# Eight weight slots, blocked products, and a shorter VectorE list in a fused attention and int8 feed-forward kernel

## The chip, the cores and the metric

The kernel runs on one Trainium2 chip, on all 8 of its cores. The tokens are split: each core computes 128 rows of the 1,024 output rows, and each core reads all the feed-forward weights and the whole context of its batch. No core talks to another. The metric is the device time of the slowest core in microseconds (us). Time before: 146.15 us, the median of 3 runs (145.85 to 147.25).

## What is computed

For x of (2, 512, 1024) and ctx of (2, 1024, 1024), in float32, cut to what matters:

```python
def fake_quant(x, scale, zp):                  # 0..255
    return (clip(round(x / scale + zp), 0, 255) - zp) * scale

x = x + fake_quant(layernorm(x), s1, z1) @ fake_quant(ctx, s2, z2)

y = layernorm(x)
y = y * rsqrt(mean(y * y) + 1e-6) * rmsnorm_weight
q, s     = int8 of y, one scale per row:  s = max(max|y| / 127, 1e-8)
Wgq, wsg = int8 of Wg (2752, 1024), one scale per row;  Wuq, wsu of Wu the same
gate = (q @ Wgq.T) * s * wsg.T
up   = (q @ Wuq.T) * s * wsu.T
h = silu(gate) * up
q2, s2   = int8 of h, one scale per row
Wdq, wsd = int8 of Wd (1024, 2752), one scale per row
x = x + (q2 @ Wdq.T) * s2 * wsd.T
```

The weights arrive as float32 and are quantised in the kernel, so every core takes the absolute maximum of each weight row, rounds the row to int8, turns it with TensorE and multiplies.

## The kernel before

**Tiles.** Gate and up weights come in IT = 22 tiles (w0 to w21, the last of 64 rows) of 128 rows, each holding the gate row and the up row of 1,024 floats side by side (1 MB a tile). Four tiles make a chunk of 512 columns of the hidden layer; there are NCH = 6 chunks (0 to 5), the last of 192 columns. The down weights come in KD = 8 tiles (d0 to d7) of 128 rows of 2,752 floats (1.4 MB a tile).

**A w tile's way.** SyncE (SP) issues its load into one of WS = 6 slots (`load_w`). VectorE (DVE) takes both absolute maxima (`w_max`, line 473; a pad constant beside each row does the clamp to 1e-8) and inverts them, mostly for a pair of tiles at once (`w_invert`, line 480). GpSimd (POOL) rounds the two halves to int8 (`round_w`, line 289). TensorE (PE) turns them into the PSUM buffer `tp` of three slots (`turn_w`, line 663). ScalarE (ACT) copies them out as bf16 (`empty_w`, line 327) into `w_words`. When four tiles are there, TensorE multiplies the chunk by q (`project`, line 732): eight gate matmuls and eight up matmuls, spread over the turns of the next four tiles, four a tile. A slot is free when its tile is rounded: `load_w(i)` waits for the rounding of tile i - 6. All 22 loads stand in SP's queue ahead of the down tiles.

**A chunk's way.** The row scales are turned into a row vector (`fill_rows`, line 691) and read by ScalarE (`read_rows`, line 347). VectorE multiplies the gate by its scales (`gate`, line 490), ScalarE takes the silu (`silu`, line 363), GpSimd multiplies by the up scales (`weigh_silu`, line 295), VectorE makes h (`hidden`, line 498). VectorE's list places gate(c) after w_max(4c + 9) and hidden(c) after w_max(4c + 13), as far as there are w tiles.

**A down tile's way.** The d tiles are loaded over the parts of `w_words` whose turned weights have been multiplied (`up_mm`). VectorE takes the maximum (`d_max`, line 571) into `d_part`, which also holds a constant, and a second small reduction over the two (`d_clamp`, line 576) gives the clamped maximum; then the inversion (`d_invert`, line 580). GpSimd rounds in two parts (`round_d`, line 302), TensorE turns them (`turn_d`), ScalarE copies them out (`empty_d`), and TensorE multiplies (`down`, line 749). The last tile, d7, is loaded and reduced in quarters (line 631); VectorE rounds and copies its part 0 (lines 639 and 645), GpSimd and ScalarE its part 1.

**The hidden layer's maximum.** Two reductions over h (`hidden_max`, line 503), of 2,048 and 704 columns, stand in VectorE's list after the first three down tiles. Then come the scale (`hidden_scale`), ScalarE's rounding of h (line 423), its turn (`q2T`) and the first down product.

**The end.** Output columns leave in three groups (512, 384 and 128 columns). `finish(n)` on VectorE scales a group out of PSUM (line 594) and adds x (line 597), and SP stores it (line 261).

The program's lists are written out by hand: each engine runs its instructions in order, and waits on semaphores.

## Time and profile before

| | |
|---|---|
| median of 3 runs | 146.15 us |
| the profiled execution | 146.98 us, span of its slowest core 144.8 us |
| spans of the 8 cores | 142.1 to 144.8 us |
| granted TensorE clock | 0.82 to 0.87 of full speed |
| VectorE busy | 104.8 us (72%) |
| ScalarE busy | 95.6 us (66%) |
| GpSimd busy | 86.5 us (60%) |
| TensorE matmuls | 78.7 us (54%) |
| DMA | 39.19 MB, mean 271 GB/s |

The shares of busy time are means over stages that are limited by different things: the attention until about 38 us, the w tiles until about 98 us, the down tiles until about 135 us, and the end. The profile shows core 0, the slowest. Times are counted from the start of its span. Loads of the three kinds follow one another in one queue, and "landing" is the time from issue until the last byte is there.

### The profile page before, as it was taken

To read this page: it belongs to the slowest core of one execution; us is meant where nothing else is said; L and a number is where in the kernel's file an instruction comes from. 1 tells how busy PE (TensorE), PEld (TensorE's weight loads), DVE (VectorE), ACT (ScalarE), POOL (GpSimd) and SP (SyncE) were. 2 spreads that over 40 slices of the span, in tenths; PEclk is the share of its full clock that TensorE was granted. 3 is DMA by queue.
4 is the path that set the end of the run, shared out by engine and by line. 5 is a ranking of instruction groups with operands and counts; after the bars stand their busy time and mean duration, and the time that the engine had idled before them with its cause. 6 is when DMAs were issued, how large, how long until landed. Compare 5 with 4: busy or idle time off the path is not lost.

```text
span 144.8 us, 2221 instructions; the slowest of 8 cores (142.1 to 144.8 us)
## 1 busy us (share of the span) xinstructions
PE 78.7 (54%) x655; PEld 51.9 (36%) x655; DVE 104.8 (72%) x120; ACT 95.6 (66%) x85; POOL 86.5 (60%) x87
## 2 busy tenths in 40 slices
PE   0050593641034199766483946588927117987980
PEld 0040231220012065433252523444516015976970
DVE  0072060287899999868993997399999999999691
ACT  4037956565825468999675749298627769699750
POOL 3002569541056589969668783997498706888500
PEclk9999999996555559999997799689995555699997
DMA  2899999999997979999999999999999999400022
GB/s 71 196 294 317 355 337 317 317 344 339 358 333 222 294 263 292 321 303 301 349 346 324 328 337 281 273 414 283 303 353 328 322 359 316 181 6 5 0 75 72
DMA packets 5994, 39.19 MB, mean 271 GB/s; under 512 B 800, under 2 KB 1056, under 8 KB 1824
## 3 DMA queue, kind: packets, MB, share of 16 engines
q1 hardware_dynamic: 5840, 39.06, 83.0%
q8 instruction: 5, 0.08, 0.2%
q14 instruction: 5, 0.04, 0.2%
q10 hardware_dynamic: 144, 0.01, 0.1%
HBM read 38.54 MB, written 0.52 MB: 270 GB/s over the span
## 4 chain that ended last, share of the span: by engine, by line
DMA 31%; DVE 26%; issue 12%; ACT 9%; PE 9%; POOL 7%; SPq 2%; DVEq 1%; POOLq 0%; ACTq 0%
DMA w_words<-ctx 14%; DMA w_words<-w_down 11%; DVE w_amax L473 10%; DMA w_slots<-w_gate_up 7%; DVE d_part L571 6%; POOL w_int L289 5%; ACT wdT L327 4%; PE y_acc L749 3%; PE tp L663 2%; DVE h_max L503 2%; ACT w_slots L423 2%; ACT q2T L327 2%; DVE h L498 1%; DVE wdT L645 1%; PE gu L732 1%
## 5 line engine op out<-in xcount | busy, mean ns | idle before, releaser
L473 DVE TENSOR_REDUCE w_amax<-w_slots 128x2 f32<-128x2050 f32 (+1 forms) x16 | 36.4, 2286 | 18.2 <-DMA w_slots<-w_gate_up 18.2
L327 ACT ACTIVATE w_words<-tp 128x2048 bf16<-128x2048 int8 (+1 forms) x22 | 40.2, 1837 | 14.2 <-PE tp L663 14.2
L289 POOL TENSOR_SCALAR w_int<-w_slots,w_inv 128x1024 int8<-128x1024 f32 (+1 forms) x32 | 35.2, 1118 | 17.9 <-DVE w_inv L480 17.9
L663 PE MATMUL tp<-ident,w_int 128*128 128x128 f16 (+1 forms) x176 | 18.3, 236 | 25.3 <-POOL w_int L289 25.3
L302 POOL TENSOR_SCALAR w_slots<-w_words,d_inv 128x1216 int8<-128x1216 f32 (+1 forms) x15 | 21.7, 1453 | 11.8 <-PE tp L663 6.4
L663 PEld LDWEIGHTS tp<-ident,w_int 128*128 128x128 f16 (+1 forms) x176 | 12.1, 104 | 35.9 <-issue 34.1
L571 DVE TENSOR_REDUCE d_part<-w_words 128x1 f32<-128x2752 f32 x7 | 21.1, 3015 | 0.0
L327 ACT ACTIVATE wdT<-tp 128x1536 bf16<-128x1536 int8 (+2 forms) x15 | 18.7, 1329 | 1.9 <-PE tp L663 1.9
L281 POOL TENSOR_SCALAR wdT<-wdT 128x1024 bf16<-128x1024 uint8 x8 | 8.3, 1044 | 14.3 <-ACT wdT L341 14.1
L289 POOL TENSOR_SCALAR w_int<-wdT,w_inv 128x1024 int8<-128x1024 f32 x12 | 13.2, 1116 | 5.4 <-DVE w_inv L480 5.4
L473 DVE TENSOR_REDUCE w_amax<-wdT 128x2 f32<-128x2050 f32 x6 | 13.6, 2286 | 2.7 <-DMA wdT<-w_gate_up 2.7
L663 PE MATMUL tp<-ident,w_slots 128*128 128x128 f16 (+1 forms) x99 | 10.2, 265 | 9.4 <-ACT w_slots L423 6.6
L347 ACT ACTIVATE w_rows<-row_ps 128x512 f32<-128x512 f32 (+3 forms) x15 | 8.0, 533 | 9.2 <-PE row_ps L691 7.9
L732 PE MATMUL gu<-w_words,qT 128*128 128x512 bf16 x48 | 13.5, 415 | 0.0
L663 PEld LDWEIGHTS tp<-ident,w_slots 128*128 128x128 f16 (+1 forms) x99 | 8.4, 123 | 11.1 <-issue 11.0
L341 ACT ACTIVATE wdT<-w_words,prm,cst 128x1024 uint8<-128x1024 f32 x8 | 9.7, 1232 | 4.1 <-DMA w_words<-ctx 4.1
L732 PE MATMUL y_acc<-w_words,qT 128*128 128x512 bf16 (+1 forms) x48 | 10.5, 350 | 2.8 <-DVE h L498 2.7
L749 PE MATMUL y_acc<-wdT,q2T 128*128 128x128 bf16 (+1 forms) x154 | 10.7, 232 | 0.5 <-ACT q2T L327 0.5
L749 PEld LDWEIGHTS y_acc<-wdT,q2T 128*128 128x128 bf16 (+1 forms) x154 | 9.9, 104 | 0.7 <-issue 0.7
L691 PE MATMUL row_ps<-ident,w_amax 128*128 128x128 f32 (+1 forms) x44 | 8.5, 317 | 0.2 <-issue 0.2
L711 PE MATMUL gu<-wdT,ones 128*128 128x512 bf16 x16 | 5.8, 447 | 3.7 <-POOL wdT L281 3.6
L663 PE MATMUL tp<-ident,wdT 128*128 128x128 f16 x8 | 1.2, 299 | 11.2 <-ACT wdT L400 6.4
(94 smaller groups left out, 100.8 us busy)
## 6 DMA issues: line engine op xcount, KB each, us to landing
w_slots<-w_gate_up SPq DMA_DIRECT2D x15, 1024.0 KB, 12.6
w_words<-w_down SPq DMA_DIRECT2D x7, 1376.0 KB, 19.7
wdT<-w_gate_up SPq DMA_DIRECT2D x6, 1024.0 KB, 11.9
w_words<-ctx SPq DMA_DIRECT2D x4, 1024.0 KB, 14.9
w_words<-w_down SPq DMA_DIRECT2D x4, 344.0 KB, 16.8
x_t<-x SPq DMA_DIRECT2D x1, 512.0 KB, 6.0
w_slots<-w_gate_up SPq DMA_DIRECT2D x1, 512.0 KB, 13.1
out<-yw SPq DMA_DIRECT2D x1, 256.0 KB, 2.0
```

Of the source, the lines that this page charges most:

```text
L281: pool.tensor_scalar(ctx_q[:, k, :], ctx_int[:, k % CI, :], -CENTRE, 1.0, ALU.add, ALU.mult)\
L289: pool.tensor_scalar(w_int[0:rows(i), i % WQ, n * D:(n + 1) * D], w_floats(i)[:, n * D:(n + 1) * D], w_inv[0:rows(i), i, n:n + 1], Q_MAX7, ...
L302: pool.tensor_scalar(d_int[:, j % 2, part_cols(g)], d_stage[j][:, part_cols(g)], d_inv[:, j:j + 1], Q_MAX7, ALU.mult, ALU.mult).then_inc(d ...
L327: nc.scalar.activation(dst, turned(n, blocks, width, dt), ACT.Copy, bias=bias).then_inc(tp_emptied, 1)
L341: nc.scalar.activation(ctx_int[:, k % CI, :], ctx_pair[k // 2][:, k % 2 * D:(k % 2 + 1) * D], ACT.Identity, bias=prm[:, 3:4], scale=cst[:, ...
L347: nc.scalar.activation(dst, row_ps[:, 0:dst.shape[1]], ACT.Copy, scale=1.0 / Q_MAX7).then_inc(row_read, 1)
L473: nc.vector.tensor_reduce(w_amax[0:rows(i), i, :], with_pads, AX_X, ALU.max, apply_absolute_value=True).then_inc(w_maxed, 1)
L571: nc.vector.tensor_reduce(d_part[:, j, 0:1], d_stage[j], AX_X, ALU.max, apply_absolute_value=True).then_inc(d_maxed, 1)
L663: last = nc.tensor.transpose(tp[0:cols, n % TPS, b * P:b * P + part], words[:, at:at + cols], ident16[0:part, 0:part])
L691: last = nc.tensor.transpose(row_ps[:, b * P:b * P + part], column.to_broadcast([part, P]), ident32[0:part, 0:part])
L732: ins = nc.tensor.matmul(gate_up[c][:, n, 0:cols], qT[:, k, :], wT[c][:, n, k, :], start=(k == 0), stop=(k == KD - 1))
L749: last = nc.tensor.matmul(y, q2T[0:pair_rows(k), k, :], wdT[0:pair_rows(k), k, j * P:(j + 1) * P], start=(k == 0), stop=(k == 2 * IB - 1))
```

## The change

It has six parts.

1. **Eight slots.** WS goes from 6 to 8. The two new slots lie in a region that holds the quantised context and the first part of a norm vector until the attention is done, so `load_w(6)` now waits for the attention's products (`attn_mm`) and `load_w(7)` for `yw_made` (line 541), with all later loads behind them. From w8 on, load i waits for the rounding of tile i - 8. VectorE writes the pads of the two slots (two memsets) before w2.
2. **Blocked products.** TensorE does the eight gate matmuls of chunk c in one go after turning tile 4c + 4, and the eight up matmuls after tile 4c + 5.
3. **Places in the lists.** VectorE: gate(c) after w_max(4c + 8), hidden(c) after w_max(4c + 11), and a maximum over each of chunks 0, 1 and 2 one tile later. Left for the down stage is one maximum over chunks 3 to 5 (1,216 columns). hidden(3) and hidden(4) come one down tile earlier. ScalarE: silu(c) after tile 4c + 6. GpSimd: the weighing after tile 4c + 8.
4. **Constants between the down tiles.** Each d tile is staged at a pitch of 2,753 floats, with a constant in the gap (two GpSimd memsets, which wait for `up_mm`), and one reduction over 2,753 elements replaces `d_max` and `d_clamp` for d0 to d6.
5. **Two last parts.** d7 is loaded and reduced in halves instead of quarters.
6. **First output group.** ScalarE reads its scales before the last down tile's predecessor is copied out, copies the 512 columns out of PSUM with the scale s2, and GpSimd multiplies and adds x. `finish(0)` leaves VectorE. TensorE turns part 0 of d7 ahead of the second group's row fill instead of behind it.

The core of the diff:

```diff
-    WS = 6
+    WS = 8
-        w_words = sb("w_words", [P, KD * I], F32)
+        w_words = sb("w_words", [P, KD * (I + 1)], F32)
-        d_stage = [w_words[:, j * I:(j + 1) * I] for j in range(KD)]
+        d_stage = [w_words[:, j * (I + 1):j * (I + 1) + I] for j in range(KD)]
+        d_padded = [w_words[:, j * (I + 1):(j + 1) * (I + 1)] for j in range(KD)]
+        freed_slots = early[:, 0:2 * SLOT].rearrange("p (s w) -> p s w", s=2)
...
                 if i >= WS:
                     sp.wait_ge(w_rounded, 2 * (i - WS) + 2)
+                elif i == WS - 2:
+                    sp.wait_ge(attn_mm, 2)
+                elif i == WS - 1:
+                    sp.wait_ge(yw_made, 1)
...
-                    for n in range(4):
+                    for n in range(2):
...
+                if i == IT - 3:
+                    pool.wait_ge(up_mm, last_chunk_in(3) + 1)
+                    pool.memset(d_pads[:, 0:4, :], SCALE_MIN * Q_MAX7).then_inc(d_pads_set, 1)
+                if i >= WEIGH_AT and (i - WEIGH_AT) % PER == 0:
+                    weigh_silu((i - WEIGH_AT) // PER)
...
+            pool.wait_ge(y_copied, 1)
+            pool.wait_ge(row_read, row_no["d", 0] + 1)
+            pool.tensor_tensor(y_buf[:, first], y_buf[:, first], d_rows[:, first], ALU.mult)
+            pool.wait_ge(first_scaled, 1)
+            pool.tensor_tensor(y_buf[:, first], y_buf[:, first], x_t[:, first], ALU.add)
...
+                if j == LAST - 2:
+                    act.wait_ge(h_made, NCH - 1)
+                    read_rows(("d", 0), d_rows[:, 0:PER * P])
+            act.wait_ge(down_mm, PER)
+            nc.scalar.activation(y_buf[:, 0:PER * P], y_flat[:, 0:PER * P], ACT.Copy, scale=s2[:, 0:1])
...
+                if i >= GATE_AT and (i - GATE_AT) % PER == 0:
+                    gate((i - GATE_AT) // PER)
+                if i >= HIDDEN_AT and (i - HIDDEN_AT) % PER == 0:
+                    hidden((i - HIDDEN_AT) // PER)
+                if i > HIDDEN_AT and (i - HIDDEN_AT) % PER == 1:
+                    hidden_max(c, c, c + 1)
...
-                nc.vector.tensor_reduce(d_part[:, j, 0:1], d_stage[j], AX_X, ALU.max,
-            def d_clamp(j0, j1):
+                dve.wait_ge(d_pads_set, 1 if j < 4 else 2)
+                nc.vector.tensor_reduce(d_amax[:, j:j + 1], d_padded[j], AX_X, ALU.max,
...
-            finish(0)
...
+            for i in range(PER, IT):
+                turn_w(i)
+                c = i // PER - 1
+                if i % PER in (0, 1):
+                    fill_w_rows(c, i % PER)
+                    for k in range(KD):
+                        project(c, i % PER, k)
...
+            turn_d_part(LAST, 0)
             fill_d_rows(1)
-            turn_d(LAST)
+            turn_d_part(LAST, 1)
```

## Rows read from the trace of the kernel before

**Rows 1.** The page's 40 slices of 3.62 us: DMA busy tenths, GB/s.

```profile
DMA  2899999999997979999999999999999999400022
GB/s 71 196 294 317 355 337 317 317 344 339 358 333 222 294 263 292 321 303 301 349 346 324 328 337 281 273 414 283 303 353 328 322 359 316 181 6 5 0 75 72
```

**Rows 2.** Stretches: length, busy us of five engines, granted clock, DMA share, GB/s.

```profile
35.00:39.00 4.00, 0.00 (x0) 0.00 (x0) 3.48 (x8) 3.39 (x5) 0.00 (x0) 0.50 1.01 348
43.00:46.00 3.00, 1.35 (x10) 0.69 (x8) 2.90 (x4) 1.63 (x1) 2.72 (x3) 0.50 0.66 175
46.00:50.00 4.00, 0.79 (x7) 0.58 (x8) 3.90 (x3) 2.12 (x2) 1.51 (x3) 0.50 1.00 307
50.00:54.00 4.00, 3.49 (x18) 2.07 (x17) 3.90 (x4) 2.37 (x2) 3.37 (x4) 0.50 0.77 272
54.00:58.00 4.00, 3.63 (x33) 2.35 (x30) 3.90 (x4) 3.02 (x3) 4.00 (x5) 0.98 1.03 299
```

**Rows 3.** Timeline of SP: start, us, line, load, count.

```profile
23.05 23.39 SPq L235 DMA_DIRECT2D w_slots<-w_gate_up  x4
```

**Rows 4.** The chain that ended last, merged: start, us, what.

```profile
82.98 15.50 DMA w_words<-w_down
```

**Rows 5.** Timeline of VectorE to the w stage's end (idle before in brackets).

```profile
34.88 1.28 DVE L541 SCALAR_TENSOR_TENSOR yw<-x_t,less_mean,wdT 128x1024 f32<-128x1024 f32 x1 [0.18 <-DVE less_mean L538]
...
48.22 4.48 DVE L473 TENSOR_REDUCE w_amax<-w_slots 128x2 f32<-128x2050 f32 x2
...
52.91 4.48 DVE L473 TENSOR_REDUCE w_amax<-w_slots 128x2 f32<-128x2050 f32 x2
...
92.97 2.29 DVE L473 TENSOR_REDUCE w_amax<-w_slots 128x2 f32<-128x2050 f32 x1 [2.72 <-DMA w_slots<-w_gate_up]
...
98.80 0.74 DVE L498 SCALAR_TENSOR_TENSOR h<-gu,s_act,g_buf 128x512 f32<-128x512 f32 x1
```

**Rows 6.** Timeline of VectorE, down stage.

```profile
99.46 3.01 DVE L571 TENSOR_REDUCE d_part<-w_words 128x1 f32<-128x2752 f32 x1
...
102.58 0.15 DVE L576 TENSOR_REDUCE d_amax<-d_part 128x1 f32<-128x2 f32 x1
102.84 0.16 DVE L580 RECIPROCAL d_inv<-d_amax 128x1 f32<-128x1 f32 x1
...
112.64 2.28 DVE L503 TENSOR_REDUCE h_max<-h 128x1 f32<-128x2048 f32 x1
...
115.34 0.89 DVE L503 TENSOR_REDUCE h_max<-h 128x1 f32<-128x704 f32 x1
...
127.41 3.02 DVE L571 TENSOR_REDUCE d_part<-w_words 128x1 f32<-128x2752 f32 x1
...
130.90 3.20 DVE L631 TENSOR_REDUCE d_part<-w_words 128x1 f32<-128x688 f32 x4
```

**Rows 7.** Timeline of ScalarE and GpSimd, from the rounding of h on.

```profile
117.11 2.77 ACT L423 ACTIVATE w_slots<-h,m 128x1536 int8<-128x1536 f32 x2 [2.21 <-DVE m L586]
...
125.95 10.10 ACT L327 ACTIVATE wdT<-tp 128x1536 bf16<-128x1536 int8 x8 [1.13 <-PE tp L663]
...
134.86 2.05 POOL L302 TENSOR_SCALAR w_slots<-w_words,d_inv 128x1216 int8<-128x1216 f32 x1 [0.87 <-DVE d_inv L580]
```

**Rows 8.** Timeline of VectorE and TensorE, the end.

```profile
136.64 0.75 DVE L594 SCALAR_TENSOR_TENSOR yw<-y_acc,s,w_rows 128x512 f32<-128x512 f32 x1 [0.80 <-ACT w_rows L347]
...
138.10 1.75 DVE L645 CAST wdT<-tp 128x1536 bf16<-128x1536 int8 x1
...
139.05 0.27 PE L691 MATMUL row_ps<-ident,d_amax 128*128 128x128 f32 x1
...
140.00 1.39 PE L749 MATMUL gu<-wdT,q2T 128*128 128x128 bf16 x22 [0.68 <-DVE wdT L645]
```

**Rows 9.** Groups by line on GpSimd: busy, mean ns, idle before.

```profile
L302 POOL TENSOR_SCALAR w_slots<-w_words,d_inv 128x1216 int8<-128x1216 f32 (+1 forms) x15 | 21.7, 1453 | 11.8 <-PE tp L663 6.4 <-ACT g_buf L363 2.7 <-DVE d_inv L580 2.7
...
L295 POOL TENSOR_TENSOR g_buf<-g_buf,w_rows 128x512 f32<-128x512 f32 (+1 forms) x6 | 6.9, 1152 | 0.0
```

More of the change, by code:

```diff
@@ L52, in build_program @@
     CTX_CHUNK = 3
-    HIDDEN_AT = 5
+    GATE_AT = 8
+    HIDDEN_AT = 11
+    SILU_AT = 6
+    WEIGH_AT = 8
     W_BEFORE_Q = 2
@@ L178, in build_program @@
         d_in = [sem(f"d_in{j}") for j in range(KD)]
-        d_last_in = [sem(f"d_last_in{n}") for n in range(4)]
+        d_last_in = [sem(f"d_last_in{n}") for n in range(2)]
         out_stored = sem("out_stored")
@@ L319, in _ @@
             round_d(LAST, 1)
+            first = slice(0, PER * P)
+            pool.wait_ge(y_copied, 1)
+            pool.wait_ge(row_read, row_no["d", 0] + 1)
+            pool.tensor_tensor(y_buf[:, first], y_buf[:, first], d_rows[:, first], ALU.mult).then_inc(first_scaled, 1)
+            pool.wait_ge(first_scaled, 1)
+            pool.tensor_tensor(y_buf[:, first], y_buf[:, first], x_t[:, first], ALU.add).then_inc(first_made, 1)
         @block.scalar
@@ L402, in _ @@
             for i in range(W_BEFORE_Q, IT):
-                c, r = i // PER - 1, i % PER
                 empty_w(i)
-                if i == IT - 1:
-                    silu(NCH - 3)
-                if r == 0:
-                    read_gate_rows(c)
-                if r == 1 and c >= 0:
-                    read_up_rows(c)
-                if r == 0 and 0 < c < NCH - 2:
-                    silu(c - 1)
+                if i >= PER and i % PER == 0:
+                    read_gate_rows(i // PER - 1)
+                if i >= PER and i % PER == 1:
+                    read_up_rows(i // PER - 1)
+                if i >= SILU_AT and (i - SILU_AT) % PER == 0:
+                    silu((i - SILU_AT) // PER)
             read_gate_rows(NCH - 1)
+            silu(4)
             read_up_rows(NCH - 1)
-            silu(NCH - 2)
-            silu(NCH - 1)
-            for j in range(Q2_AFTER + 1):
-                for g in range(len(parts)):
-                    empty_d(j, g)
+            silu(5)
+            empty_d(0, 0)
+            empty_d(0, 1)
+            empty_d(1, 0)
+            empty_d(1, 1)
             act.wait_ge(h_coef, 1)
@@ L555, in _ @@
             nc.vector.tensor_tensor(q_scale[:, :], inv, factor, ALU.mult).then_inc(q_coef, 1)
+            for col in (PAD - 1, PAD + 2 * D):
+                nc.vector.memset(freed_slots[:, :, col:col + 1], SCALE_MIN * Q_MAX7).then_inc(freed_pads_set, 1)
             for i in range(2, IT):
@@ L671, in turn_w, with turn_d_part @@
                      (w_rounded, 2 * i + 2, words[:, D // 2:D], D // 2))
+            def turn_d_part(j, g):
+                cols = part_cols(g)
+                words = d_int[:, j % 2, cols].bitcast(F16)
+                s, value = (d_rounded, j * len(parts) + g + 1) if j < LAST else (d_last_rounded[g], 1)
+                turn(("d", j, g), P, (s, value, words, (cols.stop - cols.start) // 2))
             def turn_d(j):
                 for g in range(len(parts)):
-                    cols = part_cols(g)
-                    words = d_int[:, j % 2, cols].bitcast(F16)
-                    s, value = (d_rounded, j * len(parts) + g + 1) if j < LAST else (d_last_rounded[g], 1)
-                    turn(("d", j, g), P, (s, value, words, (cols.stop - cols.start) // 2))
+                    turn_d_part(j, g)
             def turn_q2():
@@ L770, in _ @@
                 turn_w(i)
-            for c in range(NCH - 1):
-                among = chunk_tiles(c + 1)
-                steps = [(n, k) for n in range(2) for k in range(KD)]
-                for t, i in enumerate(among):
-                    turn_w(i)
-                    if t == 0:
-                        fill_w_rows(c, 0)
-                    if t == len(among) // 2:
-                        fill_w_rows(c, 1)
-                    for step in steps[t * len(steps) // len(among):(t + 1) * len(steps) // len(among)]:
-                        project(c, *step)
+            for i in range(PER, IT):
[5 more added lines that the diff above has]
+                        project(c, i % PER, k)
             for n in range(2):
```

70 lines of the change are left out of this document (33 added, 37 removed).

## The prediction

> **What bounds the kernel now.** I read the page's DMA rows first, then stretches by window, then each engine's timeline, and last the chain that ended last. The DMA rows show a stream that runs almost without a break to slice 34, so until about 126.5 us, at 317 to 358 GB/s where it is full, with a dip to 222, 294, 263 and 292 in slices 12 to 15 [rows 1]. In the windows the dip lies at 43 to 58 us, at 175, 307, 272 and 299 GB/s; two of its four windows have a DMA share of 0.66 and 0.77, against 348 GB/s and a full share at 35 to 39 us [rows 2]. SP's rows say why: w6 to w9 are issued over 23.39 us from 23.05 on, each when a slot has been rounded [rows 3]. VectorE is meanwhile busy without a gap (3.90 of 4.00 us [rows 2]): it had the attention's end to do (line 541 at 34.88 [rows 5]) and now works off the six slots.
>
> From about 60 us on VectorE waits for loads. The last full w tile, w20, starts at 92.97 after 2.72 us of idling [rows 5], and d0 lands at 82.98 + 15.50 = 98.48 [rows 4]. From 99.46 to 134.1 VectorE is the bound: reductions of 3.01 us, each followed by a clamp and an inversion, with no wait for a load [rows 6]. ScalarE is almost as full (eight copies back to back in 10.10 us [rows 7]). The end is a chain from d7's rounding over the turn, VectorE's copy at 138.10 and the last product at 140.00 [rows 8].
>
> **The change part by part**, against the profiled span of 144.8 us; that execution took 146.98 us, 0.83 more than the median of 146.15, so I move the median by the difference.
>
> *Eight slots.* The full rate is taken as 335 GB/s, between the 348 of rows 2 and the lower full slices of rows 1. The dip lacks 3 x 160 + 4 x 28 + 4 x 63 + 4 x 36 = 988 KB, or 2.9 us. With eight slots w7 is issued when line 541 is done, at 34.88 + 1.28 = 36.16 [rows 5], and w8 and w9 right behind it instead of by 46.4, and the dip is gone. w6 is issued later than now (after the attention's products instead of at 23.05), but by 36.2 only 10.45 MB have moved (the first ten slices of rows 1) of the 11.0 MB of x, ctx and w0 to w5, so the queue is not empty: no cost. Everything behind shifts by 2.9: w20 can start at 90.1, d0 lands at 95.6, the stream ends at 123.6.
>
> *Places in the lists.* Before d_max(0) stand w20, w21, gate(3) and now the maximum of chunk 2; hidden(2) has moved ahead of w20. From 90.1: 2.4 for w20 with its inversion, 0.65 for the gate, 0.6 for the maximum, 2.4 for w21, which gives 96.1, where 99.46 is measured [rows 6]: **3.4 us**, with d0 there. Can VectorE keep up? Two tiles take 52.91 - 48.22 = 4.69 [rows 5], so w6 to w21 take 37.5; four gates, three h products (0.74 each [rows 5], some 0.1 less in step) and three maxima of about 0.65 add 6.5. From 48.22, with 0.2 for the new pad memsets, that ends at 92.4: cover of 3.7 us, and the earliest that any DMA gain can reach.
>
> *Blocked products.* Eight matmuls in a row lie between turns. gate(c) is asked for four tiles later. At the clock of 0.50 of 46 to 54 us [rows 2] the first block can hold gate(0) back by up to 0.5 us, which the cover of 3.7 takes in. The later ones I cost at nothing for the same reason; without the cover each would be late by about that.
>
> *Constants between the down tiles.* Clamp to inversion is 102.84 - 102.58 = 0.26 [rows 6], seven times: **1.8 us**, six before d_max(6) and the seventh ahead of d7. The two memsets stand in GpSimd's queue behind w19 and before round_d(1, 0); their waits (chunk 2's and chunk 4's up products) are over by then.
>
> *The hidden maximum.* The two reductions of 2.28 and 0.89 [rows 6] fit 0.16 + 1.034 ns an element. One of 1,216 elements takes 1.42: with one step less, **1.7 us** saved, all ahead of the scale of h.
>
> *Two last parts.* Four take 3.20 [rows 6]; two of 1,376 elements take 2 x 1.58 by the same fit: nothing. The second half waits for a landing by 123.6, long over.
>
> *First group.* VectorE loses the step from 136.64 to 138.10 and a wait of 0.80 [rows 8]. But the copy needs part 0 turned, and TensorE turns it only after products 4 and 5, at about 137.4 on the old clock, so it ends at about 139.3. TensorE itself is ready for the last product at 139.05 + 0.27 = 139.32, where it starts at 140.00 [rows 8]. So **0.6 us** and no more. ScalarE gets a PSUM copy of 512 columns, and its row read of as many moves ahead of d6's copies; its copies of 1,536 and 1,280 columns take 1.26 each [rows 7], so I take 0.6 for either (bounds 0.4 and 1.26). GpSimd's two operations of 1.27 (mean 1.15 with one small form [rows 9]) start after its 2.05 [rows 7], at 136.95, and end at 139.5, 2.5 before the last group is finished, so hidden.
>
> The sum is 3.4 + 1.8 + 1.7 + 0.6 = 7.5. Two covers are thin. The load of d6 lands three microseconds ahead of the stream's end, at about 120.6, and VectorE asks for it at 127.41 - 3.4 - 1.7 - 1.6 = 120.7 [rows 6]. And ScalarE's chain from the rounding of h (117.11 to 136.05 [rows 7]) moves by only 3.4 + 0.8 + 1.7 = 5.9 and gets 0.6 longer: it ends at 130.7, and behind it stand the PSUM copy, a row read of 0.5 and d7's part 1 of 1.2, to 133.0, where the last product's second half (140.00 + 0.7 on the old clock [rows 8]) wants it at about 133.2. I take off 0.5 for these: **7.0 us**, so 137.8 us of span and 146.15 - 7.0 = **139.15**.
>
> **The rivals.**
>
> *A: the memory was the bound all along.* The dip is refilled, but the stream loses as much elsewhere, since eight cores pull at once; slices 24 and 25 (281 and 273 with all slots queued) speak for it, 414 in slice 26 against [rows 1]. Then w20 and d0 stay, d_max(0) starts at about 98.6, but d6 lands at about 123.5 and sets the end: 3.0 for d_max(6), then 13.5 (144.8 - 130.43 less 0.26 and 0.6), so 140.1 plus some waits. About 4 to 4.5 us gained: 142.
>
> *B: the stream gains more.* If the slots also starve it at 62 to 82 us (301 and 303 in slices 17 and 18), another 1 to 2 us come, until VectorE's 92.4 stops it: 137.
>
> *C: slower, by the staging pitch.* At 2,753 floats d1 to d6 start 4 to 24 bytes off the alignment that every destination has now. No row of before shows such a load. They are 8.3 MB, 25 us at 335 GB/s, on the path through d6. The bound below is 0. Above, rows 2's worst window (175 GB/s) would make them 47 us. Time is back at 146.15 when d6 lands 7.0 + 0.5 us late, so at 30% longer loads (4.1 to 5.4 us a tile); at 40% it is 148.5. I take 0, since all else about the rows (11 KB runs) is as now. The Trainium skill (DMA: Bandwidth & Descriptors, section How a descriptor splits into AXI transactions) says that a descriptor off a 256-byte boundary costs an extra partial transaction: by our arithmetic one in 44 of an 11 KB run, an estimate of 0.6 us on six tiles. No run here shows it.
>
> *D: the first group holds up the last.* GpSimd's rounding beside VectorE's rounding of d7 takes 2.05 us for 1,216 columns [rows 7], where the mean of that line is 1.45 with larger forms among it [rows 9]: one engine is held by the other. GpSimd's add of 1.27 can stand in front of VectorE's add for group 1 in the same way, above all when ScalarE's copy is late. Then the 0.6 of the end shrinks to about 0.1: 139.65. The Trainium skill (SBUF — State Buffer, section Who interferes with whom) says that the two engines share a port pair as an exclusive lock, which a VectorE operation with two SBUF inputs also needs against a GpSimd one that reads SBUF; by that rule this case is the one to expect, and the row of 2.05 agrees.
>
> *E: no change.* TensorE's blocks or the new order hold up the slots by as much as two more slots give, and ScalarE's chain becomes the bound of the end. Each needs more than 3 us where I count 0.5. 145 to 147.
>
> **How the numbers follow.** Forecast 0.48 (its own range 137.5 to 140.8), D 0.14, A 0.18, B 0.07, C 0.07, E 0.06. The range 137.0 to 142.8 takes in the forecast, D, half of B's and most of A's cases and leaves C and E out, under 0.2. A measurement of this kernel can tell about 1% (1.5 us) from no change. Faster by over 1% are the forecast, D, A and B: 0.87. Within 1%: E and a little of C, 0.07. Slower: 0.06.
>
> **What would show it.** Right: no GB/s slice under 300 between 43 and 58 us, w8 issued by 37 us, VectorE's first down reduction at 95 to 97 us, 3.25 us from one down reduction to the next instead of 3.49, ScalarE's rounding of h at 111 to 112, the last product 0.1 us after TensorE is ready, a span near 137.8. Wrong: VectorE idle before d5 or d6 on a load (A, or C if those loads take over 5 us each), d_max(0) after 98, idle before the gates on TensorE, or the last add waiting for GpSimd.

## The result, and the profile after

The changed kernel takes **142.01 us** (median of 4 runs, 141.65 to 142.84) against 146.06 for the kernel before beside it: the ratio is 0.9715, with a 95% interval of 0.9647 to 0.9783. That is 4.05 us gained where 7.0 were forecast: the time lies outside the forecast's own range (137.5 to 140.8) and inside the wide one (137.0 to 142.8), which was drawn to take in rival A as well. The profiled execution took 141.85 us; its slowest core is core 6, with a span of 139.1.

The prediction read core 0 of the kernel before, the slowest. Here the same points are taken on all 8 cores, and the median over the cores is shown; each is the start of an instruction on VectorE, in us.

| kernel | w20 | first down reduction | scale of h | d6's reduction | rounding of d7 | span |
|---|---|---|---|---|---|---|
| before, core 0 (the one predicted from) | 92.97 | 99.46 | 116.85 | 127.41 | 134.81 | 144.8 |
| before | 90.56 | 97.23 | 114.62 | 125.19 | 132.58 | 142.9 |
| after | 89.06 | 95.50 | 111.03 | 121.48 | 128.56 | 138.05 |
| gained | 1.5 | 1.7 | 3.6 | 3.7 | 4.0 | 4.85 |
| forecast | 2.9 | 3.4 | 5.9 | 6.7 | 6.9 | 7.0 |

The gain in the span (4.85) and in the time (4.05) differ because the one profiled execution of each kernel isn't the median of its runs, and because the time is that of the slowest core.

The two DMA rows of the page after (core 1, slices of 3.48 us), to be laid beside [rows 1]:

```profile
DMA  3999999999999999999999999999999999810004
GB/s 108 224 309 297 337 342 321 339 344 288 372 330 344 280 346 332 318 356 323 335 335 328 318 349 248 196 395 402 283 310 329 333 333 328 310 76 5 0 2 151
```

The windows of core 6, with the columns of [rows 2]:

```profile
43.00:46.00 3.00, 1.17 (x8) 0.69 (x8) 3.00 (x2) 2.39 (x2) 1.30 (x2) 0.50 1.03 325
46.00:50.00 4.00, 1.44 (x11) 1.24 (x12) 3.90 (x4) 1.18 (x2) 3.21 (x3) 0.50 0.95 328
50.00:54.00 4.00, 3.78 (x17) 1.86 (x17) 3.47 (x4) 2.19 (x2) 3.29 (x4) 0.57 1.01 348
54.00:58.00 4.00, 3.29 (x33) 2.15 (x29) 3.90 (x4) 3.43 (x3) 2.96 (x4) 1.00 1.02 330
```

The dip at 43 to 58 us is gone: 325, 328, 348 and 330 GB/s, where [rows 2] have 175, 307, 272 and 299. On core 1 one slice stays under the 300 of the forecast, slice 13 with 280 at 45 to 49 us. And slices 24 and 25 (84 to 90 us) are at 248 and 196. [rows 1] have a weaker dip there, 281 and 273; it becomes important below.

VectorE after, core 6, from w10 to the second down tile (idle before in brackets), beside [rows 5, 6]:

```profile
62.37 0.75 DVE L527 SCALAR_TENSOR_TENSOR h<-gu,s_act,g_buf 128x512 f32<-128x512 f32 x1 [0.56 <-POOL g_buf L310]
...
66.68 0.69 DVE L519 TENSOR_TENSOR g_buf<-y_acc,w_rows 128x512 f32<-128x512 f32 x1 [1.36 <-PE y_acc L757]
...
90.62 2.29 DVE L502 TENSOR_REDUCE w_amax<-wdT 128x2 f32<-128x2050 f32 x1 [2.74 <-DMA wdT<-w_gate_up]
...
97.06 3.02 DVE L604 TENSOR_REDUCE d_amax<-w_words 128x1 f32<-128x2753 f32 x1
...
100.93 0.69 DVE L519 TENSOR_TENSOR g_buf<-gu,w_rows 128x512 f32<-128x512 f32 x1 [0.58 <-PE gu L757]
```

Here stand the two things that the prediction got wrong. w20 is still waited for, by 2.74 us on this core and by 0.84 or more on 7 of the 8; and waits on TensorE ahead of the gates are new: before, gate(4) (at 100.2 to 103.1) waited for nothing on any core, after, it waits 0.27 to 2.26 on seven. The 2.26 is on core 4, the one core that has w20 in time. The chain that ended last on core 6 goes through both of them: gate(1)'s block from 60.75 to 66.5, the load of w20 from 72.95 to 90.53, and gate(4)'s block from 97.42.

The middle and the end went much as forecast. VectorE after, core 6:

```profile
110.84 1.42 DVE L532 TENSOR_REDUCE h_max<-h 128x1 f32<-128x1216 f32 x1
...
116.18 0.16 DVE L609 RECIPROCAL d_inv<-d_amax 128x1 f32<-128x1 f32 x1
116.35 3.02 DVE L604 TENSOR_REDUCE d_amax<-w_words 128x1 f32<-128x2753 f32 x1
...
126.23 3.08 DVE L654 TENSOR_REDUCE d_part<-w_words 128x1 f32<-128x1376 f32 x2
...
132.73 1.76 DVE L667 CAST wdT<-tp 128x1536 bf16<-128x1536 int8 x1 [1.68 <-PE tp L685]
```

TensorE at the same end, beside [rows 8]:

```profile
134.31 0.27 PE L716 MATMUL row_ps<-ident,d_amax 128*128 128x128 f32 x1
134.64 1.39 PE L774 MATMUL gu<-wdT,q2T 128*128 128x128 bf16 x22
```

The maximum of 1,216 elements takes 1.42 us, the figure that the prediction worked out. VectorE's copy now waits for TensorE (1.68), and the last product starts 0.06 us after the row turn, where the kernel before waited 0.68 more for the copy.

### The profile page after: what moved, and what is told of

It is laid out like the page before. It is cut to its first block, busy times and chain, and to the rows that moved or that the text cites. A ratio compares the mean times of both kernels' runs of the same rounds, so it can differ in the third digit from the quotient of the medians.

```text
span 139.0 us, 2221 instructions; the slowest of 8 cores (136.8 to 139.1 us)
## 1 busy us (share of the span) xinstructions
PE 81.9 (59%) x655; PEld 53.7 (39%) x655; DVE 103.2 (74%) x113; ACT 95.7 (69%) x86; POOL 89.1 (64%) x91
## 2 busy tenths in 40 slices
DMA packets 5706, 39.19 MB, mean 282 GB/s; under 512 B 768, under 2 KB 1024, under 8 KB 1536
## 4 chain that ended last, share of the span: by engine, by line
DVE 33%; PE 19%; issue 17%; DMA 11%; POOL 10%; ACT 6%; SPq 1%; DVEq 1%; POOLq 0%; ACTq 0%
DVE w_amax L502 13%; DVE d_amax L604 11%; DMA w_slots<-w_gate_up 11%; PE gu L757 7%; POOL w_int L304 7%; PE tp L685 3%; ACT w_words L354 3%; PE y_acc L757 3%; DVE h_max L532 2%; PE gu L736 2%; PE y_acc L736 2%; POOL g_buf L310 2%; PE y_acc L774 2%; PE row_ps L716 2%; ACT g_buf L390 1%
## 5 line engine op out<-in xcount | busy, mean ns | idle before, releaser
L304 POOL TENSOR_SCALAR w_int<-w_slots,w_inv 128x1024 int8<-128x1024 f32 x24 | 26.5, 1118 | 17.7 <-DVE w_inv L509 16.2
L502 DVE TENSOR_REDUCE w_amax<-w_slots 128x2 f32<-128x2050 f32 x12 | 27.2, 2284 | 13.6 <-DMA w_slots<-w_gate_up 13.6
L685 PE MATMUL tp<-ident,w_int 128*128 128x128 f16 (+1 forms) x176 | 16.0, 236 | 17.9 <-POOL w_int L304 17.9
L304 POOL TENSOR_SCALAR w_int<-wdT,w_inv 128x1024 int8<-128x1024 f32 (+1 forms) x20 | 22.0, 1116 | 4.6 <-DVE w_inv L509 4.2
L502 DVE TENSOR_REDUCE w_amax<-wdT 128x2 f32<-128x2050 f32 (+1 forms) x10 | 22.6, 2282 | 0.8 <-DMA wdT<-w_gate_up 0.8
L604 DVE TENSOR_REDUCE d_amax<-w_words 128x1 f32<-128x2753 f32 x7 | 21.1, 3017 | 0.0
L757 PE MATMUL gu<-w_words,qT 128*128 128x512 bf16 x48 | 15.2, 474 | 0.9 <-ACT w_words L354 0.9
L757 PE MATMUL y_acc<-w_words,qT 128*128 128x512 bf16 (+1 forms) x48 | 11.9, 401 | 2.3 <-ACT w_words L354 2.3
L310 POOL TENSOR_TENSOR g_buf<-g_buf,w_rows 128x512 f32<-128x512 f32 (+1 forms) x6 | 6.9, 1153 | 4.9 <-ACT g_buf L390 4.9
L736 PE MATMUL gu<-wdT,ones 128*128 128x512 bf16 x16 | 6.6, 502 | 4.1 <-POOL wdT L296 4.1
```

The costliest lines, as they stand in the source:

```text
L304: pool.tensor_scalar(w_int[0:rows(i), i % WQ, n * D:(n + 1) * D], w_floats(i)[:, n * D:(n + 1) * D], w_inv[0:rows(i), i, n:n + 1], Q_MAX7, ...
L310: pool.tensor_tensor(g_buf[:, c % 2, 0:cols], g_buf[:, c % 2, 0:cols], w_rows[:, c % 2, 1, 0:cols], ALU.mult)\
L502: nc.vector.tensor_reduce(w_amax[0:rows(i), i, :], with_pads, AX_X, ALU.max, apply_absolute_value=True).then_inc(w_maxed, 1)
L604: nc.vector.tensor_reduce(d_amax[:, j:j + 1], d_padded[j], AX_X, ALU.max, apply_absolute_value=True).then_inc(d_clamped, 1)
L685: last = nc.tensor.transpose(tp[0:cols, n % TPS, b * P:b * P + part], words[:, at:at + cols], ident16[0:part, 0:part])
L736: last = nc.tensor.matmul(acc[:, half, :], lhs, ctx_q[:, k, half * BANK:(half + 1) * BANK], start=(k == 0), stop=(k == KS - 1))
```

## The experiments

All ratios are to the kernel before, run beside the kernel in question on the same chip; intervals are 95%.

### Which part of the change brings what

Three kernels take the change apart. The first has only the eight slots (part 1):

```diff
-    WS = 6
+    WS = 8
...
+                elif i == WS - 2:
+                    sp.wait_ge(attn_mm, 2)
+                elif i == WS - 1:
+                    sp.wait_ge(yw_made, 1)
```

> The kernel before with eight slots and nothing else (the pads of the two new slots, and the waits of w6 and w7). Theory 1 (the slots were a bound, and their gain survives): the stretches at 43 to 58 us lose their dip, VectorE's waits for w loads fall from 6.9 to 8.2 us a core to under 3.5, d_max(0) starts 1.5 to 3 us earlier in the median of the cores (97.2 before), and the time falls by 1.5 to 3 us, to 143 to 144.5. Rival 2 (memory was the bound all along): the dip goes but w20 and d0 stay where they were, d_max(0) at 96.8 or later, under 0.7 us gained. Rival 3 (eight slots pay only together with the new places): VectorE is stopped elsewhere, and its idling changes name only.

The second has only parts 4 to 6 (constants, two last parts, first output group) on the kernel before:

```diff
-                nc.vector.tensor_reduce(d_part[:, j, 0:1], d_stage[j], AX_X, ALU.max,
+                nc.vector.tensor_reduce(d_amax[:, j:j + 1], d_padded[j], AX_X, ALU.max,
...
-            finish(0)
```

> The kernel before with parts 4, 5 and 6 alone (constants between the down tiles, two last parts, first group on ScalarE and GpSimd): six slots, spread products, places of before. By the forecast's terms 1.8 + 0 + 0.6 = 2.4 us, less 0.5 if the step from inversion to the next maximum is 0.17 instead of 0.10 as in the changed kernel's trace: 1.9 to 2.4 us gained, 143.7 to 144.2, with d_max steps of 3.29. Rival (the down stage is paced by its loads or by ScalarE, so a shorter VectorE list gives little): under 1 us gained and VectorE idle before d5 or d6, or ScalarE's copies back to back to the end.

The third is the changed kernel without parts 2 and 3: products spread over the turns again, and the old places in the lists.

```diff
-                if i % PER in (0, 1):
-                    fill_w_rows(c, i % PER)
-                    for k in range(KD):
-                        project(c, i % PER, k)
...
+                    for step in steps[t * len(steps) // len(among):(t + 1) * len(steps) // len(among)]:
+                        project(c, *step)
```

> The changed kernel without parts 2 and 3 of the change: products spread four a tile, gates, h products, silus and the maxima of h in the places and sizes of before; eight slots, constants between the down tiles, two last parts and the first group on ScalarE and GpSimd stay. Theory 1 (the blocks cost about what the new places give: 1.36 us of waiting for gate(1) on every core, 0.56 for hidden(0), 0.2 to 2.3 for gate(4), a granted clock of 0.81 instead of 0.84): the waits on TensorE vanish, the clock is back at 0.84, the hidden maximum costs 1.7 us again, and the time is within 1 us of the changed kernel's 142.0. Rival 2 (blocks cost nothing, the missing gain lies in the loads): over 2 us slower than the changed kernel, 144 or more.

| kernel | median us | ratio | w20 | first down reduction | scale of h | span |
|---|---|---|---|---|---|---|
| slots only | 144.68 | 0.990 (0.982 to 0.997) | 89.46 | 96.25 | 114.04 | 142.0 |
| parts 4 to 6 only | 145.09 | 0.987 (0.983 to 0.991) | 90.58 | 97.03 | 113.75 | 140.6 |
| without parts 2 and 3 | 143.79 | 0.980 (0.976 to 0.985) | 89.22 | 95.66 | 112.39 | 138.8 |
| all | 142.01 | 0.972 (0.965 to 0.978) | 89.06 | 95.50 | 111.03 | 138.05 |

The parts add up within their intervals. Slots alone give 1.0% (1.5 us), at the low end of what was expected and with 1.0 us instead of 1.5 to 3 at the first down reduction; parts 4 to 6 alone give 1.3% (1.9 us), both 2.0%, and blocks and places another 0.9% or so (142.01 against 143.79 us, between the two expectations). The columns say where: the slots move the first down reduction by 1.0 alone; blocks and places leave it alone (95.66 and 95.50), and bring 1.4 at the scale of h, which is the hidden maximum taken out of the down stage, less the waits ahead of gate(4) that are treated below. The intervals are wide enough that no single step of 1% is sharp, so the positions in the traces carry part of the reading. They scatter too: two later kernels (pad waits, later gates alone) have the same VectorE list as the changed kernel up to the first down reduction, and their medians there are 95.41 and 94.80 beside 95.50. A difference under 0.7 us between two single traces is therefore not read.

The slots were then taken away from the changed kernel (WS = 6, the rest as it is):

```diff
-    WS = 8
+    WS = 6
...
```

> The changed kernel with six slots, all else kept. Theory 1 (the slots are worth 1.5 us whatever else is there, as they were alone): 143.5, and load waits of VectorE back at 5 to 8 us a core. Rival 2 (the blocked products hold back the rounding, which frees the slots, so six slots suffer more under them): 144.5 or more. Rival 3 (waits on TensorE have taken the slots' place): within 0.5 us of 142.0.

144.12 us, 0.9874 (0.9811 to 0.9938), against 0.9715 with them: the slots are worth 1.6% within the change and 1.0% alone, which the intervals don't tell apart. With six, w20 starts at 91.02 and the first down reduction at 97.59, so they are worth 2.1 us there, not 3.4.

### Why did the slots bring half of the forecast?

The stream itself did what was forecast. Summed over windows, in MB, median of the cores:

```
until (us)            55     60     65     80     84     88     92     96
before             16.32  17.81  19.37  24.30  25.68  27.03  27.87  29.48
slots only         16.80  18.41  20.10  25.12  26.49  27.42  28.63  30.21
after              16.85  18.52  20.16  25.14  26.51  27.43  28.60  30.17
before, wide load  16.34  17.80  19.36  24.36  25.72  27.12  28.44  29.76
after, wide load   16.96  18.62  20.32  25.31  26.62  27.97  29.34  30.64
```

By 84 us the kernel after is 0.83 MB ahead, 2.5 us at 335 GB/s. Yet w20 starts only 1.5 us earlier, and it starts late against the bytes too: x, ctx and w0 to w20 are 26.7 MB, moved by about 85 us, and most cores idle for w20 until 88 or later. Behind w20 in the queue stands w21, whose 64 rows lie on 64 partitions. So its load was spread over all 128 partitions, one row of 1,024 floats on each instead of two. (What is computed from w21 still reads the old layout, so the last 64 hidden columns don't come out right; every other instruction is the same.)

```diff
+                if i == IT - 1:
+                    sp.dma_start(w_slot[i % WS][:, PAD:PAD + D], wgu_d[i * P:i * P + rows(i), :, :].rearrange("i n d -> (i n) d"))\
+                        .then_inc(w_in[i % WS], 16)
+                    return
```

> The changed kernel, with the load of the half tile w21 (64 rows, 0.5 MB) spread over all 128 partitions, one row of 1,024 floats in each, instead of two rows in each of 64 partitions. What is computed from it is left as it is, so the last 64 hidden columns are wrong; every instruction but this load is the same. Theory 1 (the dip to 133 to 260 GB/s at 84 to 90 us, and with it the late landing of w20, comes from w21's load on half the partitions): the dip is gone or above 290 GB/s, w20 starts at 87 to 88 instead of 89.1 in the median of the cores, d_max(0) at 94 to 94.5 instead of 95.5, and 0.7 to 2 us are gained on the changed kernel's 142.0. Rival 2 (the dip comes from the change of tensor, from gate and up rows to down rows, or from the eight cores drifting apart): the dip stays, under 0.3 us gained.

And the same edit on the kernel before (with the same 64 columns not right):

> The kernel before with the same wide load of w21, and the last 64 hidden columns wrong in the same way. Its trace has the same dip (258 GB/s at 90 to 94 us). Theory 1: w20's wait of 1.2 to 2.7 us at 90 to 93 us shrinks by about 1 and d_max(0) comes 0.5 to 1.5 earlier than 97.2; time 144.5 to 146 where the kernel before has 146 to 147. Rival 2: no change beyond 0.3 us, the dip stays.

The windows around the dip on core 1, first of the kernel after, then with the wide load:

```profile
84.00:86.00 2.00, 0.56 (x7) 0.45 (x8) 2.00 (x2) 2.00 (x3) 2.00 (x3) 0.90 1.20 262
86.00:88.00 2.00, 2.00 (x11) 1.39 (x10) 1.90 (x3) 2.00 (x2) 2.00 (x3) 0.50 0.87 133
88.00:90.00 2.00, 2.00 (x12) 0.90 (x11) 1.16 (x2) 0.87 (x2) 2.00 (x3) 0.75 1.13 253
```

```profile
84.00:86.00 2.00, 0.70 (x8) 0.58 (x9) 1.36 (x2) 2.00 (x2) 2.00 (x3) 0.82 1.06 361
86.00:88.00 2.00, 2.00 (x10) 1.29 (x8) 2.00 (x1) 1.99 (x2) 2.00 (x3) 0.50 1.00 323
88.00:90.00 2.00, 2.00 (x15) 1.05 (x14) 1.90 (x4) 0.73 (x2) 2.00 (x2) 0.83 0.98 325
```

262, 133 and 253 GB/s become 361, 323 and 325. Over the cores, the median rate from 88 to 92 us on the kernel before goes from 210 to 330 GB/s with the same edit (from the table of bytes above). The last column but one, the DMA share, stands at 0.87 to 1.20 in both: a busy share doesn't show this loss, only the bytes do. w20 starts 1.5 us earlier (87.61) and is waited for on no core, and the first down reduction starts at 94.04. On the kernel before the edit moves w20 by 1.7 (90.56 to 88.84) and gives 145.05 us, 0.994 (0.989 to 0.999): the late w20 was in the kernel before as well. The Trainium skill (SBUF — State Buffer, section Door 1: The DMA port swizzle) says that DMA bandwidth depends on how many of 16 ports the partitions reach, and that partition bit 6 chooses between the two of a cluster, so partitions 0 to 63 reach 8. The trace agrees in direction, with 133 to 262 GB/s against 320 or more. That the load in front of the narrow one lands late as well is what these two runs add.

So the slots' 2.5 us of stream were cut twice. With the narrow load w20 lands late. With the wide one no core of the changed kernel waits for w20, so VectorE itself sets the 87.6: the whole change then moves w20 from 88.84 to 87.61, by 1.2, though the stream leads by 0.85 MB at 88 us. The prediction's floor for the first down reduction, 92.4, was too low by 1.6. Why the narrow load costs w20 another microsecond of its lead after the change (1.5 of 2.5 arrive) stays open, and so does most of what VectorE had lost on its way: the last kernel below, without the wait ahead of gate(1), reaches w20 at 87.15, which is within the scatter.

The wide load on the changed kernel gives 141.81 us, 0.9743 (0.9679 to 0.9806): no gain, though the down stage began 1.5 us earlier. VectorE of that kernel, core 2, says where it went:

```profile
95.13 3.02 DVE L608 TENSOR_REDUCE d_amax<-w_words 128x1 f32<-128x2753 f32 x1
...
100.69 0.69 DVE L523 TENSOR_TENSOR g_buf<-gu,w_rows 128x512 f32<-128x512 f32 x1 [2.27 <-PE gu L761]
```

gate(4) now waits for its products, 1.4 to 2.3 us on seven of the eight cores and 0.2 on the eighth, and the scale of h is at 111.34 where it was at 111.03.

### Where do the waits on TensorE come from?

Take gate(1) first, the wait of 1.36. ScalarE and TensorE of the kernel after, core 6:

```profile
58.83 1.28 ACT L390 ACT_TABLE_LOAD   x1
```

```profile
63.24 3.19 PE L757 MATMUL y_acc<-w_words,qT 128*128 128x512 bf16 x7 [2.50 <-ACT w_words L354]
...
67.52 1.89 PE L757 MATMUL y_acc<-w_words,qT 128*128 128x512 bf16 x8
```

The first silu, in its new place (part 3), brings a table load of 1.28 us into ScalarE's queue between w6's and w7's copies, where the kernel before has it behind w8's; w7's copy stands behind it, TensorE waits 2.50 us for that copy, and the block then takes 3.19 us (seven of its eight matmuls are in the trace) at a granted clock of 0.50 (62 to 66 us), where the next takes 1.89 at 0.73 (66 to 68 us). The Trainium skill (ScalarE: Activation LUTs, section What ACT_TABLE_LOAD costs) gives 1,283 ns for the load itself, and the row agrees. One silu of one column ahead of w2's copy moves the table load to where ScalarE has time:

```diff
             empty(("q",), qT[:, :, :].rearrange("p (b e) t -> p b e t", e=2), DB)
+            nc.scalar.activation(table[:, :], cst[:, 9:10], ACT.Silu)
```

> The changed kernel with one silu of a single column ahead of w2's copy on ScalarE, so that the table load of 1.28 us, which stands between the copies of w6 and w7 at 58.8 us, falls where ScalarE idles. Theory 1 (gate(1) waits 1.36 us because the silu and its table load hold w7's copy, and the block then runs on a cold TensorE): the wait at 67 us falls to 0 to 0.5 and hidden(0)'s 0.56 goes too, 0.5 to 1.5 us gained on the changed kernel if VectorE's place is on the path, nothing where w20's landing sets it. Rival 2 (the wait is the block's own length, 3.19 us at the low clock): the wait stays over 1 us and the time stays at 142.0.

142.45 us, 0.969 (0.9625 to 0.9754): no gain over 0.9715. VectorE of core 3, the stretch in which gate(1) and w18 to w20 lie:

```profile
63.95 0.68 DVE L520 TENSOR_TENSOR g_buf<-y_acc,w_rows 128x512 f32<-128x512 f32 x1
...
82.86 2.29 DVE L503 TENSOR_REDUCE w_amax<-w_slots 128x2 f32<-128x2050 f32 x1 [0.79 <-DMA w_slots<-w_gate_up]
...
86.85 2.29 DVE L503 TENSOR_REDUCE w_amax<-wdT 128x2 f32<-128x2050 f32 x1 [0.68 <-DMA wdT<-w_gate_up]
```

gate(1)'s wait is gone on six cores and 0.5 to 0.6 on two, though the products still stand in a block: most of it was the table load, not the block. Loads are waited for in its place; the first down reduction stays, at 95.45. 
gate(4)'s wait has another source. Its eight matmuls stand in a row behind w20's turn in the kernel before as well, since the four matmuls a tile hold only where four tiles follow, and behind chunk 4 there are two. The row fill and the products of gate(4) on TensorE, before on core 0, then after on core 4:

```profile
98.67 0.62 PE L691 MATMUL row_ps<-ident,w_amax 128*128 128x128 f32 x4
99.12 1.89 PE L732 MATMUL gu<-w_words,qT 128*128 128x512 bf16 x8
```

```profile
94.65 1.06 PE L716 MATMUL row_ps<-ident,w_amax 128*128 128x128 f32 x4
95.98 2.69 PE L757 MATMUL gu<-w_words,qT 128*128 128x512 bf16 x8 [0.26 <-ACT w_words L354]
```

Over these two rows the granted clock is 1.00 on every core of the kernel before, and of the one without parts 2 and 3. In the changed kernel it is 0.50 to 0.65 on seven cores, and the two rows take about 1.2 us longer or more; core 0 has 1.00, and is the one whose gate(4) waits for nothing. With the wide load it is the same: one core at 1.00, with a wait of 0.20, and seven at 0.62 to 0.64. The rest of the wait needs no block: on the kernel before with the wide load, at a clock of 1.00, gate(4) waits 0.44 to 1.22 on seven cores. There VectorE no longer idles for w20, and GpSimd still rounds earlier tiles when w20's maximum is ready. Whether it is the blocks or the new places that lower the clock here no run separates, since the kernel without them lacks both.

So TensorE's early waits cost nothing as long as w20 is late, and the late w20 costs nothing as long as gate(4) waits. To test that, gate(4) and gate(5) were each moved behind one more down reduction, with their silus and hidden products, and the last chunk's maximum split off:

```diff
             d_invert(0, 1)
-            gate(NCH - 2)
             hidden(NCH - 3)
             d_max(1)
             d_invert(1, 2)
-            gate(NCH - 1)
-            hidden(NCH - 2)
+            gate(NCH - 2)
             d_max(2)
             d_invert(2, 3)
+            gate(NCH - 1)
+            hidden(NCH - 2)
+            hidden_max(3, 3, 5)
             hidden(NCH - 1)
-            hidden_max(3, 3, 6)
+            hidden_max(4, 5, 6)
```

Once alone, and once with the wide load (last 64 hidden columns wrong, as above):

> The changed kernel with the new order of VectorE's last gates alone; w21 is loaded as before, everything is computed. It is the fourth cell beside the changed kernel (ratio 0.972), the wide load alone (0.974) and both (0.961). Theory 1 (each of the two hides the other: late w20 and gate(4)'s wait stand one behind the other): d_max(0) at 95.5 as in the changed kernel, the waits of 0.3 to 2.3 us for gate(4) gone, h's scale at 110.3 to 110.8 instead of 111.0, a ratio of 0.966 to 0.970. Rival 2 (the order brings all of it and the wide load nothing): 0.961 to 0.963.

> The changed kernel with w21's wide load (the last 64 hidden columns are wrong, as in the run with that load alone) and a new order of VectorE's list after d_max(0): hidden(3), d_max(1), gate(4), d_max(2), gate(5), hidden(4), a maximum over chunks 3 and 4, hidden(5), a maximum over chunk 5; ScalarE's last two silus and GpSimd's last two weighings follow. With the wide load alone d_max(0) came 1.5 us earlier and the scale of h did not, since gate(4) waited 1.4 to 2.3 us for TensorE. Theory 1 (gate(4)'s wait behind the blocked products took the gain): with gate(4) one down tile later that wait is gone, h's scale is ready at 109.3 to 110.3 instead of 111.3 in the median, and the time falls to 140 to 141.2. Rival 2 (the loads of d1 to d3 or ScalarE's copies are the next bound): VectorE idles on w_down loads or the end does not follow, 141.5 or more.

| | w21 on 64 partitions | w21 on 128 |
|---|---|---|
| gates as in the change | 142.01, 0.9715 (0.9647 to 0.9783) | 141.81, 0.9743 (0.9679 to 0.9806) |
| gates one down tile later | 142.75, 0.9704 (0.9640 to 0.9768) | 140.58, 0.9610 (0.9541 to 0.9679) |

Either edit alone changes nothing that can be measured; both bring about 1%, and the scale of h goes from 111.03 to 109.81. gate(4) waits on no core then. Each of the two limits had hidden the other. The intervals of 0.9715 and 0.9610 overlap, so the traces (1.2 us at the scale of h, 1.45 in the median span) carry this as much as the times do; both are above the scatter of 0.7.

### The step from one down tile to the next

It was forecast at 3.25 and is 3.29 (before: 3.49). In the rows above, the reduction of d4 begins 0.17 after its inversion, at 116.18 and 116.35. The changed kernel waits for two semaphores before each reduction, the load and the pad constant; in this one the second stands only ahead of d0 and d4:

```diff
-                dve.wait_ge(d_pads_set, 1 if j < 4 else 2)
+                if j in (0, 4):
+                    dve.wait_ge(d_pads_set, 1 if j < 4 else 2)
```

> The changed kernel with VectorE's wait for the pad constants only ahead of d0 and d4 instead of ahead of each of the seven reductions. Theory 1 (the second wait makes each step from inversion to the next reduction 0.17 us instead of 0.10): steps of 3.23 instead of 3.29 between reductions without other work between them, 0.3 us in all. Rival 2 (the step is longer because the inversion now follows the long reduction directly): steps of 3.29 as before.

VectorE, core 5, for d5:

```profile
119.55 0.16 DVE L610 RECIPROCAL d_inv<-d_amax 128x1 f32<-128x1 f32 x1
119.65 3.02 DVE L605 TENSOR_REDUCE d_amax<-w_words 128x1 f32<-128x2753 f32 x1
```

Here the gap is 0.10, but not at every tile: of the 24 steps without other work between them on the eight cores, 13 are at 0.10 and 8 at 0.16 or 0.17, where the changed kernel has 22 of 24 at 0.16 or 0.17. So the second wait is part of the cause, and the rest is open. The one time, 142.44 us, shows no gain, as 0.2 us can't be seen in one run.

### A version that computes everything

The wide load needs the rest of w21's way to follow: rounding, turning and scales in the folded layout, where gate and up rows lie on neighbouring partitions. In short:

```diff
+                    nc.vector.tensor_reduce(w_amax[:, i, 0:1], w_slot[i % WS][:, PAD - 1:PAD + D], AX_X, ALU.max,
+                                            apply_absolute_value=True).then_inc(w_maxed, 1)
...
+                    for n in range(2):
+                        ins = nc.scalar.activation(wT_pairs[i // PER][:, n * DB:(n + 1) * DB, :, i0:i0 + rows(i)],
+                                                   src[:, :, :, n:2 * rows(i):2], ACT.Copy)
```

> The changed kernel with the half tile w21 folded over 128 partitions all the way: wide load, one maximum over 1,025 columns instead of 2,050, two roundings of 512 columns instead of 1,024, four turns instead of eight, and two copies out. Everything is computed. Theory 1 (the load's cost plus 1.14 us of VectorE and 1.1 of GpSimd, but gate(4) still waits for TensorE after w20): w20 at 87.6 as with the wide load alone, d_max(0) at 93 to 93.5, gate(4)'s wait grows to about 3 us, time within 0.7 of the changed kernel's 142.0. Rival 2 (VectorE's place, not TensorE's, sets h's scale): 140.5 or less.

142.74 us, 0.9732 (0.9670 to 0.9793). w21's maximum is 1.1 us shorter, the first down reduction starts at 93.37, and gate(4) waits longer still, 1.2 to 5.3 us on the eight cores; VectorE, core 5, the longest:

```profile
102.16 0.69 DVE L553 TENSOR_TENSOR g_buf<-gu,w_rows 128x512 f32<-128x512 f32 x1 [5.33 <-PE gu L796]
```

That is the trade of the late w20 against gate(4) again. The last kernel puts the fold, the later gates, the early table load and the two pad waits together:

> The folded w21, the new order of the last gates, the table load ahead and the pad waits only ahead of d0 and d4, all on the changed kernel; everything is computed. Theory 1 (load of w21, gate(4)'s wait and the late w7 copy are what keeps the change from its forecast): d_max(0) at 92.5 to 93.5, h's scale at 108.5 to 110, 139 to 140.5, which is the forecast of 139.15 reached by other means. Rival 2 (the loads of d1 to d6 are next, at 4.2 us each): VectorE idles on them by 1 to 2 us and the time stays at 141 or above.

**140.6 us** (median of 6 runs, 139.35 to 140.79), 0.9573 (0.9519 to 0.9627), against the change's 0.9715 (0.9647 to 0.9783): faster than both kernels. The median first down reduction is at 93.38, the scale of h at 109.94 and the span 135.8. Seven of its cores now wait for d0, by 0.17 to 1.31 us, and all eight for gate(4), by 0.52.

## Why the prediction was right or wrong

**What bounds the kernel: right, with one row not followed up.** The dip at 43 to 58 us came from the slots, and eight slots removed it. But slices 24 and 25 of [rows 1], 281 and 273, were taken as a sign that eight cores pull at once (rival A); they are w21's narrow load, as the wide loads showed.

**The slot term failed by its size.** Forecast: 2.9 us at w20 and 3.4 at the first down reduction. Measured: 1.5 and 1.7. The stream's lead was close (0.83 MB where 0.99 were counted), and w8 to w11 were issued from 34.85 on, over 9.85 us, against w6 to w9 over 23.39 in [rows 3]; what failed is "everything behind shifts by 2.9". w20 was taken to land with its bytes, though another load in flight held it, and the floor of 92.4 was too low by 1.6, as the wide loads showed. The base was also core 0, whose w20 starts 2.4 us later than in the median core and whose wait of 2.72 [rows 5] is the longest of the eight; that it therefore had more to give back is an argument, which no run tests. It has another effect: some signs of being right, such as a first down reduction at 95 to 97 us, were positions worked out for this core, and the median core met them with half of the gain.

**The later gates, costed at nothing: wrong.** gate(0) waited 0.2 to 0.6 on five cores, where up to 0.5 was allowed for, but gate(1) waited 1.36 on all and gate(4) up to 2.3. "The later ones I cost at nothing for the same reason" took one cover of 3.7 for all of them; but a cover is spent once, and gate(4) lies in the down stage, where VectorE has none. The price was also looked for in the wrong place. gate(1)'s wait is mostly the table load at the first silu's new place, which no term of the prediction holds. gate(4)'s products were in one piece before; what is new is that they run at a granted clock of 0.50 to 0.65 instead of 1.00, on a VectorE that comes for them earlier. From the first down reduction to the scale of h each core took 17.4 before; after, it is 15.1 to 17.3, with a median of 15.9. That is 1.5 gained where the maximum (1.7) and three clamps (0.8) gave 2.5. Of the missing 1.0, some 0.2 are the clamps (next paragraph); the rest is the wait ahead of gate(4), and up to 0.4 for GpSimd ahead of hidden(4).

**Constants between the down tiles: right in kind, 0.2 short.** 3.29 a step instead of 3.25: six steps give 1.2 and not 1.56.

**The hidden maximum and the two last parts: right.** 1.42 for 1,216 elements; 3.08 instead of 3.20 for d7.

**The first group: right, 0.5 for 0.6.** From d7's rounding to the end of the span the cores took 10.0 (median) and take 9.5. The wait moved from the copy to TensorE, as worked out. Rival D was partly there. Two cores of the kernel after, the addition of group 1 on VectorE and of group 0 on GpSimd, first core 4, then core 7:

```profile
133.18 1.28 DVE L626 TENSOR_TENSOR yw<-yw,x_t 128x384 f32<-128x384 f32 x1
...
132.78 1.27 POOL L346 TENSOR_TENSOR yw<-yw,x_t 128x512 f32<-128x512 f32 x1
```

```profile
134.14 0.56 DVE L626 TENSOR_TENSOR yw<-yw,x_t 128x384 f32<-128x384 f32 x1
...
132.73 1.27 POOL L346 TENSOR_TENSOR yw<-yw,x_t 128x512 f32<-128x512 f32 x1
```

Where GpSimd's addition is still running, VectorE's takes 1.28 us, and where it is over, 0.56. It takes 0.95 to 1.29 on six cores and 0.56 on two. So the one holds up the other, as rival D had it, and the price here is at most 0.7; the gain of the end held all the same, since that addition isn't the last one.

**The rivals.** A's figure, 142, is the time that came, by luck and not by its mechanism: the bytes' lead held, and VectorE waits for a down tile on one core alone (core 7, d6, 0.99). C, the staging pitch, isn't seen either: slices 28 to 34 of the page after carry 318 GB/s on the mean, where slices 27 to 33 of [rows 1] carry 323. (A down tile lands 18.8 to 22.0 us after its issue, median of the tiles on each core, where it took 17.3 to 19.7; but it is issued earlier, with more loads still in flight, so this figure doesn't price the alignment.) B and E fell.

In one sum, on medians over the cores: 1.7 to the first down reduction, 1.5 to the scale of h, 0.5 to d6, 0.3 to d7's rounding and 0.5 to the end are 4.5, against 4.85 between the median spans (a sum of medians isn't the median of sums). Against the forecast 1.7 are missing at the slots, 0.8 at gate(4) and hidden(4), 0.4 at the constants and 0.1 at the first group; the 0.5 that was taken off for two thin covers goes against them and leaves the 2.5.

## What to carry to other kernels

Look at all cores before predicting from the slowest one: a wait that is unusually long there need not be a loss that the change gives back. An instruction that brings a table load along costs more than its own time where it is moved to: look at what stands behind it. When a limit is removed, work out for each later wait what stands right behind it; two limits in a row each hide the other, so that either edit alone measures nothing and only the pair pays. And look at the bytes per slice, not at the DMA busy share, for loads that reach only half of the partitions: they slow down loads in front of them too.

## What was not expected of the hardware

- With a load of 0.5 MB on 64 partitions in the queue the stream of core 1 ran at 133 to 262 GB/s for 6 us, at a DMA share of 0.87 to 1.20, and the load ahead of it in the queue was late by 1.5 to 1.7 us. On 128 partitions neither was seen (323 to 361 GB/s).
- The granted clock fell though the kernel became faster: 0.82 to 0.87 over the span before, 0.80 to 0.83 after, and 0.82 to 0.86 in the kernel without parts 2 and 3. The same eight matmuls ahead of gate(4) took 1.89 us at a clock of 1.00 before and 2.6 to 3.2 at 0.50 to 0.65 after.
- With a second wait ahead of a VectorE instruction the step from the inversion to the next reduction was 0.17 us instead of 0.10, and on 13 of 24 steps 0.10 came back when that wait was left out.
